# Graph layers on one Trainium2 core: the value mix of the Heads stage in bursts of four quarters in place of two

## The chip, the cores and the metric

One core of a Trainium2 chip runs the whole program as one launch. The metric is the device time of that launch in microseconds (us).

## What is computed

The input is x (8 batches, 1024 nodes, 64 channels) and one adjacency matrix of 1024 x 1024. Four graph layers follow each other, each with a layernorm and a ReLU ahead and a residual sum behind. The change touches the third one, a graph attention with 8 heads; with the output layer of the same kind behind the heads it reads:

```python
def gat_layer(x, graph, W, b):
    h = x @ W
    s = jnp.einsum('bnd,bmd->bnm', h, h) * graph
    s = jnp.where(s == 0.0, NEG_INF, s)
    a = jax.nn.softmax(s, axis=2)
    return jnp.einsum('bnm,bmd->bnd', a, h) + b
heads = jax.vmap(lambda W, b: gat_layer(flow_x, graph, W, b))(Wh, bh)
H, B, N, D = heads.shape
cat = jnp.moveaxis(heads, 0, 2).reshape(B, N, H * D)
x = jax.nn.leaky_relu(cat, negative_slope=0.01)
out = gat_layer(x, graph, W_out, b_out)
return jax.nn.leaky_relu(out, negative_slope=0.01)
```

## The kernel before

The stage `heads` makes 64 passes, one for each of 8 heads of each of 8 batches. A pass p has T = 8 steps j, one for each row tile of 128 nodes; g = 8p + j counts steps through the stage. The engines' streams are written out by hand in program order, and semaphores tie them; nothing reorders them. For one row tile the work goes through the engines in this order:

- TensorE, `scores_by_rows` (L961): six matmuls make the 128 x 1024 scores in one of two PSUM buffers `s_ps`. It stands three steps ahead and waits until VectorE has read the same buffer's last scores.
- VectorE, `multiply` (L991, mult(j) below) by the adjacency, `find_zeros` (L996) and `mask` (L1001), which also takes the row minimum. Its order in a pass is mult(j), mask(j-1), find_zeros(j) for j = 2 to 9, where 8 and 9 are the steps 0 and 1 of the next pass.
- ScalarE, `exponents` (L1014, exp(j)): one step ahead, exp(j+1) in step j.
- TensorE, `turn` (L971): eight 128 x 128 transposes into two PSUM banks `turned`. It waits for exp(j), and for each bank until ScalarE has copied it.
- ScalarE, `keep_turned` (L1024, copy(j)): two copies into one of the two halves of `prob_t`. It stands behind exp(j+1) in ScalarE's order. The half of `prob_t` of steps 0 to 3 and that of 4 to 7 are filled in turn.
- TensorE, `mix_values` (L981): the product of values and one half of `prob_t`, in four quarters that accumulate in `o_ps`. Half 1 of the pass before is mixed in steps 0 to 3, half 0 of this pass in steps 4 to 7. The first quarter waits for the copies of the half and until `o_ps` is read; the last one releases `normalise` and the half of `prob_t` (`av_ok`).
- VectorE, `normalise` (L1333) ahead of mult(3) and mult(7). TensorE, `head_out` (L1109) in steps 0 and 5; ScalarE adds the bias (L1211, L1213) in steps 1 and 7; GpSimd makes the leaky ReLU (L1260). TensorE, `project` (L1116), behind the mix of step 7; ScalarE copies its result (`keep_part`, L1219) and GpSimd adds it up.
- TensorE, `make_v` (L1101 to L1103) in step 2: the keys of the next head; ScalarE and VectorE (`low_v`, L1325) split them.

In two passes of each batch (`turning`) TensorE also transposes the next batch's x in step 3, behind the mix (`turn_x`, L1094); ScalarE splits it in step 4 (L1199, L1200) and VectorE in j = 7 ahead of `normalise` (`low_x`, L1318, L1320), all through the one PSUM bank `misc`.

Of the kernel before, what the change touches and what calls it, by code (L numbers as in the profile page):

```python
# [43 lines left out]
def build_kernel(nc, x, adj, emb, l0_w, l0_b, l1_w, wh, bh, w_out, b_out, l3_w, out):  # L44
# [9 lines left out]
    with ExitStack() as whole:  # L54
# [974 lines left out]
        def heads(proj):  # L1029
# [8 lines left out]
            with ExitStack() as ctx:  # L1038
# [30 lines left out]
                def pairs(eng):  # L1069

                    with eng.Fori(0, LOOPED) as i:
                        yield i, False
                    yield TURNING, True
                    yield H // 2 - 1, False

                def base(b, i, s, turning):
                    start = 3 + PER_BATCH * b
                    if isinstance(i, int):
                        return start + 2 * USES * i + ((USES + 1) * s if turning else 2 * (i > TURNING) + USES * s)
                    return start + 2 * USES * i + USES * s  # L1080

                def late(use, turning):
                    return use + 1 if turning and use > V else use
# [5 lines left out]
                def turn_x(pe, use, k, count):  # L1089

                    pe.wait_ge(batch_ok, count)
                    pe.wait_ge(misc_used, use + 1)
                    for m in range(4):
                        ins = nc.tensor.transpose(misc[:, m * P:(m + 1) * P],  # L1094
                                                  batch_x[:, 4 * k + m].rearrange("p k c -> p (k c)"), ident[:])
                    ins.then_inc(misc_ok, 1)

                def make_v(pe, use, xx, count):
                    pe.wait_ge(m_ok, count)
                    pe.wait_ge(misc_used, use + 1)  # L1100
                    nc.tensor.matmul(misc[:], m_now[:, 0], keys_h[:, xx], start=True, stop=False)  # L1101
                    nc.tensor.matmul(misc[:], m_now[:, 1], keys_h[:, xx], start=False, stop=False)
                    nc.tensor.matmul(misc[:], m_now[:, 0], keys_l[:, xx], start=False, stop=True).then_inc(misc_ok, 1)  # L1103

                def head_out(pe, slot, p, use, half):
                    pe.wait_ge(w_ok, p + 1)
                    pe.wait_ge(att.av_used, 2 * p + half + 1)
                    pe.wait_ge(misc_used, use + 1)
                    nc.tensor.matmul(misc[:], w_now[:, slot, 0:HID], o_norm[:, half], start=True, stop=True)\  # L1109
                        .then_inc(misc_ok, 1)  # L1110

                def project(pe, p, use, w):
                    pe.wait_ge(cat_ok, 2 * p + 2)
                    pe.wait_ge(misc_used, use + 1)
                    for k in range(2):
                        ins = nc.tensor.matmul(misc[k * C:(k + 1) * C, :], w, cat[:, halves(k)], start=True,  # L1116
                                               stop=True, skip_group_check=True)
                    ins.then_inc(misc_ok, 1)
# [10 lines left out]
                @block.sync  # L1129
                def _(sp):  # L1130
                    sp.wait_ge(att.start_ok, 5)
                    sp.wait_ge(zeroed, 2)
                    with sp.Fori(0, PASSES // 2) as i:
                        for s in range(2):
                            p = 2 * i + s
                            spread(sp, 1 - s, 1, 2 * p + 1, 2 * p + 1, p + 1)
                            spread(sp, s, 0, 2 * p + 2, 2 * p + 1, p + 1)
                    p = PASSES
                    spread(sp, 1, 1, 2 * p + 1, 2 * p + 1, p + 1)
                    sp.wait_ge(rows_ok[0], 16 * p + 1)  # L1140
                    sp.wait_ge(rows_ok[1], 16 * p + 16)

                @block.tensor
                def _(pe):
                    for k in range(2):
                        turn_x(pe, k, k, 1)
                    make_v(pe, 2, 0, 1)
                    pe.wait_ge(misc_used, 4)
                    for j in range(3):
                        att.scores_by_rows(pe, 0, 0, j, j)  # L1150
                    pe.wait_ge(att.start_ok, 5)
                    def head_pair(b, c, i, turning, last):

                        for s in range(2):
                            p = H * b + 2 * i + s
                            at = base(b, i, s, turning)
                            xx_next = 1 - c if s and last else c
                            for j in range(T):
                                g = T * p + j
                                if j < 5:  # L1160
                                    att.scores_by_rows(pe, s, c, j + 3, g + 3)
                                else:
                                    if j == 5:
                                        pe.wait_ge(misc_used, at + V + 2)
                                    att.scores_by_rows(pe, 1 - s, xx_next, j - 5, g + 3)
                                att.turn(pe, j, g)
                                for quarter in (j % 4 - 1, j % 4) if j % 2 else ():
                                    if j < 4:
                                        att.mix_values(pe, 1 - s, 1, quarter, 2 * p, T * p - 1)
                                    else:  # L1170
                                        if quarter == 0:
                                            pe.wait_ge(values_ok, p + 1)
                                        att.mix_values(pe, s, 0, quarter, 2 * p + 1, T * p + 3)
                                if j in (0, 5):
                                    head_out(pe, 1 - s, p, at + late(CAT[j // 5], turning), j // 5)
                                elif j == 2:
                                    make_v(pe, at + V, xx_next, p + 2)
                                elif j == 3 and turning:
                                    turn_x(pe, at + V + 1, s, b + 2)
                                if j == 7:  # L1180
                                    project(pe, p, at + late(PROJ, turning), w_now[:, 1 - s, HID + 2:])

                    with pe.Fori(0, B // 2) as pair:
                        for c in range(2):
                            b = 2 * pair + c
                            for i, turning in pairs(pe):
                                head_pair(b, c, i, turning, isinstance(i, int) and i == H // 2 - 1)

                    p, at = PASSES, 3 + PER_BATCH * B
                    for quarter in range(4):  # L1190
                        att.mix_values(pe, 1, 1, quarter, 2 * p, T * p - 1)
                    for half in range(2):
                        head_out(pe, 1, p, at + half, half)
                    project(pe, p, at + 2, w_now[:, 1, HID + 2:])
# [451 lines left out]
```

## Time and profile before

| | |
|---|---|
| median of 3 runs | 2679.48 us (2675.36 to 2680.3) |
| profiled execution | 2676.39 us, span 2674.5 us |
| TensorE matmuls busy | 2447.4 us, 92% of the span |
| VectorE busy | 2213.1 us, 83% |
| ScalarE busy | 1894.1 us, 71% |
| GpSimd busy | 505.8 us, 19% |
| mean granted TensorE clock | 0.966 |

The busy shares are means over all stages. The Heads stage lies from about 480 to 2230 us of the span; in it TensorE and VectorE are both nearly always busy. The ends of matmuls are modelled in the profile, so the starts of TensorE's rows are what to measure by: from one row's start to the next is the time that the first took of the engine. "[0.29 <-PE s_psh L961]" at a row's end is idle time ahead of it and who ended it.

### The profile page before, as it was taken

What the parts mean: (1) busy time and instruction counts of PE and PEld (TensorE: products, weight loads), DVE (VectorE), ACT (ScalarE), POOL (GpSimd) and SP (SyncE); (2) the same over time, 40 slices, a digit from 0 to 9 for tenths busy, and PEclk for the clock granted to TensorE, in tenths of its full rate; (3) what the DMA queues carried; (4) which work ended last, traced back from release to release, by engine and by line L of the source; (5) the groups of instructions that cost most, each with busy time, mean ns of one, the idle gap of its engine ahead of it and who ended that gap; (6) DMA issues with size and microseconds to landing.
All of it is one profiled execution on the core that took longest, in us unless ns stands there. A gap on an engine that the chain in (4) does not pass through costs nothing. (4 is left out here: it accounts for less than half of the span.)

```text
span 2674.5 us, 46837 instructions
## 1 busy us (share of the span) xinstructions
PE 2447.4 (92%) x14347; PEld 1484.9 (56%) x14347; DVE 2213.1 (83%) x3337; ACT 1894.1 (71%) x3505; POOL 505.8 (19%) x553
## 2 busy tenths in 40 slices
PE   4989945899999999999999999999999997999499
PEld 4779934455555555555555555555555553555277
DVE  5245555899999999999999999999999995999722
ACT  4446642687888788887878788878878885777443
POOL 1026610221212111121212121211112121000100
PEclk9989977899999999999999999999999998999799
DMA  4000000011100011011100111010101011000001
GB/s 113 0 17 0 0 0 32 17 20 21 21 21 17 22 20 21 21 21 20 21 21 20 21 22 20 17 26 17 24 17 23 18 21 40 0 0 0 0 0 32
DMA packets 63886, 51.10 MB, mean 19 GB/s; under 512 B 44376, under 2 KB 45920, under 8 KB 63456
## 3 DMA queue, kind: packets, MB, share of 16 engines
q1 hardware_dynamic: 63712, 48.98, 8.5%
q8 instruction: 84, 1.38, 0.2%
q14 instruction: 90, 0.74, 0.1%
HBM read 44.51 MB, written 4.46 MB: 18 GB/s over the span
## 5 line engine op out<-in xcount | busy, mean ns | idle before, releaser
L1014 ACT ACTIVATE scoreh<-scoreh,lowh 128x1024 f32<-128x1024 f32 x513 | 590.9, 1152 | 234.8 <-DVE lowh L1001 213.1
L991 DVE TENSOR_TENSOR scoreh<-s_psh,adjs 128x1024 f32<-128x1024 f32 x514 | 624.1, 1214 | 42.3 <-PE s_psh L961 28.0
L1001 DVE CUSTOM_DVE_ANT_0 scoreh<-scoreh,zeroh 128x1024 f32<-128x1024 f32 x513 | 655.0, 1277 | 0.0
L971 PE MATMUL turnedh<-ident,scoreh 128*128 128x128 f32 x4096 | 562.7, 280 | 16.9 <-ACT prob_th L1024 12.7
L1024 ACT ACTIVATE prob_th<-turnedh 128x512 f32<-128x512 f32 x1024 | 551.4, 592 | 16.2 <-PE turnedh L971 14.3
L971 PEld LDWEIGHTS turnedh<-ident,scoreh 128*128 128x128 f32 x4096 | 439.0, 141 | 210.4 <-issue 134.4
L981 PE MATMUL o_psh<-prob_th,valuesh 128*64 128x512 f32 x2064 | 499.5, 605 | 0.0
L996 DVE TENSOR_SCALAR zeroh<-scoreh 128x1024 f32<-128x1024 f32 x514 | 366.1, 712 | 0.1
L1260 POOL TENSOR_TENSOR cat<-cat,positive 128x512 f32<-128x512 f32 x130 | 166.8, 1283 | 1003.0 <-ACT positive L1213 1003.0
L961 PE MATMUL s_psh<-v_hh,xx_hh 64*128 64x512 f32 x1030 | 259.5, 500 | 11.5 <-issue 8.6
L961 PEld LDWEIGHTS s_psh<-v_hh,xx_hh 64*128 64x128 f32 x1030 | 96.5, 184 | 301.2 <-issue 187.6
L981 PEld LDWEIGHTS o_psh<-prob_th,valuesh 128*64 128x64 f32 x2064 | 125.4, 136 | 191.4 <-issue 190.5
L961 PE MATMUL s_psh<-v_lh,xx_hh 64*128 64x512 f32 x1030 | 206.2, 393 | 0.0
L961 PE MATMUL s_psh<-v_hh,xx_lh 64*128 64x512 f32 x1030 | 206.2, 395 | 0.0
L1109 PE MATMUL misch<-o_norm,w_now 128*128 128x512 f32 x260 | 141.0, 624 | 5.7 <-DVE o_norm L1333 5.7
L392 PE MATMUL turned<-ident,rows 128*128 128x128 f32 x320 | 47.6, 302 | 82.9 <-ACT rows L431 82.9
L699 ACT ACTIVATE scaled<-prod,emb_t 128x128 f32<-128x128 f32 x256 | 73.3, 372 | 68.0 <-PE prod L780 58.9
L961 PEld LDWEIGHTS s_psh<-v_lh,xx_hh 64*128 64x128 f32 x1030 | 98.6, 186 | 22.6
L1014 ACT ACTIVATE scoreo<-scoreo,lowo 128x1024 f32<-128x1024 f32 x65 | 74.8, 1150 | 47.2 <-DVE lowo L1001 46.2
L465 DVE TENSOR_TENSOR cols_l<-turned,cols_h 128x512 fp32r<-128x512 f32 x80 | 51.9, 686 | 60.1 <-ACT cols_h L439 60.1
L961 PEld LDWEIGHTS s_psh<-v_hh,xx_lh 64*128 64x128 f32 x1030 | 98.5, 188 | 0.1
L1014 ACT ACTIVATION_READ_ACCUMULATOR scoreh<-scoreh,lowh 128x1 f32 x513 | 98.0, 191 | 0.0
(212 smaller groups left out, 3831.5 us busy)
## 6 DMA issues: line engine op xcount, KB each, us to landing
rinv_rows<-rinv_line SPq DMA_DIRECT2D x129, 256.0 KB, 3.8
adjs<-in_adj SPq DMA_DIRECT2D x8, 512.0 KB, 7.5
rinv_line<-rinvh SPq DMA_DIRECT2D x129, 2.0 KB, 1.4
res<-in_x SPq DMA_DIRECT2D x8, 256.0 KB, 4.9
res_kept<-res SPq DMA_DIRECT2D x1, 2048.0 KB, 6.3
res_again<-res_kept SPq DMA_DIRECT2D x1, 2048.0 KB, 7.8
out<-res_again SPq DMA_DIRECT2D x8, 256.0 KB, 2.6
w_heads<-in_L_gnn_Wh SPq DMA_DIRECT2D x2, 256.0 KB
```

Source lines behind the costliest of these rows:

```text
L465: nc.vector.tensor_tensor(cols_l[:, u, cs], turned[2 * u + half][:], cols_h[:, u, cs].bitcast(F32), ALU.subtract).then_inc(low_ok, 1)
L699: ins = nc.scalar.activation(scaled[:, pair % 2, half, d - DV], late[half][:, :, d - DV], ACT.Copy, scale=emb_t[:, u, dd:dd + 1])
L961: ins = nc.tensor.matmul(self.s_ps[j % 2][:, half * HN:(half + 1) * HN], x[rows, xx, js], v[rows, slot], start=(n == 0), stop=(n == 2))
L971: ins = nc.tensor.transpose(self.turned[k][:, m * P:(m + 1) * P], self.score[:, j % 4, c:c + P], ident[:])
L981: ins = nc.tensor.matmul(self.o_ps[(m % 2) * C:(m % 2 + 1) * C, :], self.values[:, slot, m, :], self.prob_t[:, half, m, :], start=(m < 2), ...
L991: nc.vector.tensor_tensor(self.score[:, j % 4, :], self.s_ps[j % 2][:], adjs[:, j, :], ALU.mult)\
L996: nc.vector.tensor_scalar(self.zero[:, j % 2, :], self.score[:, j % 4, :], 0.0, -NEG_INF, ALU.is_equal, ALU.mult).then_inc(self.zero_ok, 1)
L1001: nc.vector.tensor_tensor_reduce(self.score[:, j % 4, :], self.score[:, j % 4, :], self.zero[:, j % 2, :], 1.0, 3.0e38, ALU.add, ALU.min, ...
L1014: nc.scalar.activation(self.score[:, j % 4, :], self.score[:, j % 4, :], ACT.Exp, scale=-1.0, bias=self.low[:, slot, j:j + 1], accum_out=s ...
L1024: nc.scalar.activation(self.prob_t[:, j // 4, 4 * k:4 * k + 4, (j % 4) * P:(j % 4 + 1) * P], self.turned[k][:].rearrange("p (m n) -> p m n ...
L1109: nc.tensor.matmul(misc[:], w_now[:, slot, 0:HID], o_norm[:, half], start=True, stop=True)\
L1260: nc.gpsimd.tensor_tensor(cat[:, halves(half)], cat[:, halves(half)], positive[:], ALU.add)\
```

## The change

In TensorE's stream of Heads the quarters of the mix stand in other steps. Before, steps 1 and 5 issue quarters 0 and 1, and steps 3 and 7 quarters 2 and 3; after, steps 3 and 7 issue all four. The streams of VectorE, ScalarE, GpSimd and the DMA queue are the same, and so is the number of matmuls. The two register waits of quarter 0 go with it to steps 3 and 7.

```diff
--- before.py
+++ after.py
@@ -1164,7 +1164,7 @@
                                         pe.wait_ge(misc_used, at + V + 2)
                                     att.scores_by_rows(pe, 1 - s, xx_next, j - 5, g + 3)
                                 att.turn(pe, j, g)
-                                for quarter in (j % 4 - 1, j % 4) if j % 2 else ():
+                                for quarter in range(4) if j % 4 == 3 else ():
                                     if j < 4:
                                         att.mix_values(pe, 1 - s, 1, quarter, 2 * p, T * p - 1)
                                     else:
```

TensorE's stream in the first half of a pass, as a difference: the end of step 1 (the mix went), and the end of step 3 (all four quarters, with the wait of quarter 0 ahead). A quarter is two matmuls of 64 x 512.

```order
 L971 MATMUL turnedh<-ident,scoreh 128x128 x4
-L978 ISA
-L981 MATMUL o_psh<-prob_th,valuesh 64x512 x4
 L956 REGISTER_ALU
 L961 MATMUL s_psh<-v_hh,xx_hh 128x512 x2
```

```order
 L971 MATMUL turnedh<-ident,scoreh 128x128 x4
-L981 MATMUL o_psh<-prob_th,valuesh 64x512 x4
+L978 ISA
+L981 MATMUL o_psh<-prob_th,valuesh 64x512 x8
 L956 REGISTER_ALU
 L961 MATMUL s_psh<-v_hh,xx_hh 128x512 x2
```

The step 2 that stands between these two places is the same in both, and so it now comes before all four quarters.

TensorE's stream at the end of step 7 and the start of the next pass, before: the turn, two quarters, project and the scores of the next pass's step 0.

```order
L968 ISA
L971 MATMUL turnedh<-ident,scoreh 128x128 x4
L968 REGISTER_ALU
L971 MATMUL turnedh<-ident,scoreh 128x128 x4
L981 MATMUL o_psh<-prob_th,valuesh 64x512 x4
L1114 REGISTER_ALU
L1116 MATMUL misch<-cat,w_now 64x512 x2
L956 ISA
L961 MATMUL s_psh<-v_hh,xx_hh 128x512 x2
```

And the same place after, with quarter 0's wait at the burst's head.

```order
L968 ISA
L971 MATMUL turnedh<-ident,scoreh 128x128 x4
L968 REGISTER_ALU
L971 MATMUL turnedh<-ident,scoreh 128x128 x4
L978 REGISTER_ALU
L981 MATMUL o_psh<-prob_th,valuesh 64x512 x8
L1114 REGISTER_ALU
L1116 MATMUL misch<-cat,w_now 64x512 x2
L956 ISA
L961 MATMUL s_psh<-v_hh,xx_hh 128x512 x2
```

Eight matmuls now stand between the turn of step 7 and project, where four stood.

## Rows read from the trace of the kernel before

**Rows 1.** The page's costliest groups: busy and mean ns, then idle and releaser.

```profile
L971 PE MATMUL turnedh<-ident,scoreh 128*128 128x128 f32 x4096 | 562.7, 280 | 16.9 <-ACT prob_th L1024 12.7
...
L1001 DVE CUSTOM_DVE_ANT_0 scoreh<-scoreh,zeroh 128x1024 f32<-128x1024 f32 x513 | 655.0, 1277 | 0.0
```

**Rows 2.** Windows: length, busy (count) of PE, PEld, DVE, ACT, POOL, then clock.

```profile
1203.56:1229.89 26.33, 26.33 (x157) 14.02 (x155) 25.88 (x38) 21.68 (x39) 4.85 (x5) 1.00 0.11 20
1256.22:1312.80 56.58, 54.71 (x320) 28.57 (x318) 54.14 (x79) 45.39 (x82) 11.30 (x12) 1.00 0.11 20
```

**Rows 3.** TensorE's timeline, ordinary passes: start, length, what, idle ahead.

```profile
1207.96 1.94 PE L981 MATMUL o_psh<-prob_th,valuesh 128*64 128x512 f32 x8
1209.83 1.13 PE L1109 MATMUL misch<-o_norm,w_now 128*128 128x512 f32 x2
...
1214.72 1.94 PE L981 MATMUL o_psh<-prob_th,valuesh 128*64 128x512 f32 x8
1216.48 1.03 PE L1116 MATMUL misch<-cat,w_now 128*64 128x512 f32 x4
1217.44 0.50 PE L961 MATMUL s_psh<-v_hh,xx_hh 64*128 64x512 f32 x2
...
1224.90 1.09 PE L971 MATMUL turnedh<-ident,scoreh 128*128 128x128 f32 x8
...
1227.55 1.09 PE L971 MATMUL turnedh<-ident,scoreh 128*128 128x128 f32 x8
...
1237.22 0.50 PE L961 MATMUL s_psh<-v_hh,xx_hh 64*128 64x512 f32 x2
...
1240.03 1.09 PE L971 MATMUL turnedh<-ident,scoreh 128*128 128x128 f32 x8
```

**Rows 4.** VectorE's timeline, ordinary passes: mult(3), mult(5), mult(7), mult(1), mult(3).

```profile
1218.45 1.23 DVE L991 TENSOR_TENSOR scoreh<-s_psh,adjs 128x1024 f32<-128x1024 f32 x1
...
1225.01 1.23 DVE L991 TENSOR_TENSOR scoreh<-s_psh,adjs 128x1024 f32<-128x1024 f32 x1 [0.29 <-PE s_psh L961]
...
1232.24 1.21 DVE L991 TENSOR_TENSOR scoreh<-s_psh,adjs 128x1024 f32<-128x1024 f32 x1
...
1238.23 1.22 DVE L991 TENSOR_TENSOR scoreh<-s_psh,adjs 128x1024 f32<-128x1024 f32 x1 [0.16 <-PE s_psh L961]
...
1244.78 1.23 DVE L991 TENSOR_TENSOR scoreh<-s_psh,adjs 128x1024 f32<-128x1024 f32 x1
```

**Rows 5.** ScalarE's timeline: copy(1), exp(3), exp(7); split and exp(7) of a turning pass.

```profile
1222.62 1.08 ACT L1024 ACTIVATE prob_th<-turnedh 128x512 f32<-128x512 f32 x2
...
1224.15 1.15 ACT L1014 ACTIVATE scoreh<-scoreh,lowh 128x1024 f32<-128x1024 f32 x1
...
1237.50 1.15 ACT L1014 ACTIVATE scoreh<-scoreh,lowh 128x1024 f32<-128x1024 f32 x1 [0.67 <-DVE lowh L1001]
...
1257.66 0.60 ACT L1199 ACTIVATE xx_hh<-misch 128x512 f32 x1 [1.70 <-PE misch L1094]
...
1266.03 1.15 ACT L1014 ACTIVATE scoreh<-scoreh,lowh 128x1024 f32<-128x1024 f32 x1 [0.67 <-DVE lowh L1001]
```

**Rows 6.** VectorE's timeline, turning pass: low_x and what follows it.

```profile
1258.96 0.69 DVE L1318 TENSOR_TENSOR xx_lh<-misch,xx_hh 128x512 f32 x1 [0.92 <-ACT keys_h L1200]
...
1260.17 0.67 DVE L1333 TENSOR_TENSOR o_norm<-o_psh,rinv_rows 128x512 f32<-128x512 f32 x1
```

**Rows 7.** TensorE's timeline, turning pass: turn_x, turn(7), mix.

```profile
1256.77 0.66 PE L1094 MATMUL misch<-ident,batch_x 128*128 128x128 f32 x4
...
1267.81 1.14 PE L971 MATMUL turnedh<-ident,scoreh 128*128 128x128 f32 x8 [0.54 <-ACT prob_th L1024]
1268.88 1.94 PE L981 MATMUL o_psh<-prob_th,valuesh 128*64 128x512 f32 x8
```

**Rows 8.** TensorE's timeline, end of Heads: four quarters in one run.

```profile
2219.76 3.65 PE L981 MATMUL o_psh<-prob_th,valuesh 128*64 128x512 f32 x16
2223.35 1.13 PE L1109 MATMUL misch<-o_norm,w_now 128*128 128x512 f32 x2
```

## The prediction

> **What bounds the kernel now.** The change touches only the Heads stage, so I read the page first for the whole and then one pass of Heads. In the page's list of costly groups the 4096 transposes of Heads' turns waited only 16.9 us in the whole stage, most of it for ScalarE [rows 1]. One ordinary pass takes 26.33 us; in it TensorE is busy for all 26.33 us and VectorE for 25.88 us, at a granted clock of 1.00 [rows 2]. So TensorE sets the pace, and VectorE is only 0.45 us behind it: it waits twice a pass for scores, 0.29 us and 0.16 us [rows 4]. Two "turning" passes, which are two of every eight, take 56.58 us, 28.29 us each, and in such a pass VectorE stands 0.92 us for a ScalarE split before it can do low_x [rows 2, 6].
>
> The timeline then gives the reserves, that is, how long each input had been ready when TensorE came to it. These decide the case. I call the blocks of step j scores(j+3), turn(j) and mix, as in the code; mult(j), exp(j) and copy(j) (keep_turned) are the work on VectorE and ScalarE. TensorE's turn(7) starts at 1240.03 [rows 3]. It needs exp(7), which starts at 1237.50, and then the first copy(6), which stands behind exp(7) on ScalarE and frees the bank [rows 5]. From an exp start to the turn that it releases are 1.78 us where TensorE really waits for it: 1266.03 to 1267.81 [rows 5, 7]. So turn(7) could have started at 1239.28, and the reserve is 0.75 us. For turn(2) the same reading is copy(1) at 1222.62 plus 0.63 us (the 1.78 less the 1.15 of the exp) = 1223.25, against a start at 1224.90: reserve 1.65 us [rows 3, 5].
>
> **The change part by part.** It adds no instruction and removes none. Two quarters go from step 1 to step 3, two from step 5 to step 7. In each half TensorE now wants to do the blocks between the old and new place 1.87 us earlier (a burst of two quarters: 1207.96 to 1209.83 [rows 3]), and then it does four quarters without a break.
>
> *The burst itself.* Four quarters in one run stand at the end of Heads: 2219.76 to 2223.35, 3.59 us, against 2 x 1.87 = 3.74 us [rows 3, 8]. Saved: 0.15 us a burst, 0.30 us a pass, if TensorE still set the pace. That is 64 x 0.30 = 19 us, the gain that the change could have.
>
> The Trainium skill, "TensorE: Matmul & The Clock Gate", section Step-by-step: what each phase is for, says that the drain of one matmul overlaps the next one's fill, so that a stream costs less than its parts apart. The 0.15 us above is that effect as this trace shows it; by it alone the change would be worth 19 us.
>
> *The wait that takes its place.* TensorE wants turn(7) 1.87 us earlier and has 0.75 us of reserve, so it stops there for about 1.1 us. The burst behind it does not get shorter, and behind the burst stand project and scores(3) of the next pass, which VectorE needs. There is then a closed loop of work, and it sets the pace if it is longer than 26.33 us. I add it up from rows of before:
> - VectorE from mult(3) to the release of exp(7): 1218.45 to 1237.50 = 19.05 us, less the 0.29 us wait at mult(5), which goes because scores(5) now come earlier: 18.76 [rows 4, 5].
> - exp(7) to turn(7), over copy(6): 1.78 [rows 5, 7].
> - turn(7) to the first mix: 1267.81 to 1268.88 = 1.07 [rows 7].
> - Four quarters: 3.59, less 0.11 because ahead of project a burst of two takes 1.76 us (1214.72 to 1216.48) and not 1.87: 3.48 [rows 3, 8].
> - project: 1216.48 to 1217.44 = 0.96 [rows 3].
> - scores to the mult that waited for them: 1237.22 to 1238.23 = 1.01 [rows 3, 4].
>
> Sum 27.06 us. The same loop with a burst of two (1.76) is 25.34 us, which is below 26.33 and why it does not bind today. So an ordinary pass grows by 27.06 - 26.33 = 0.73 us: VectorE's small waits at mult(5) and mult(1) go, and one of about 1.2 us ahead of mult(3) comes. 48 passes x 0.73 = 35 us.
>
> Could the scores pass the longer burst? In the rows head_out starts only when the mix ahead of it has had its 1.87 us, and project after its 1.76 [rows 3]; nothing passes. The Trainium skill, "PSUM — Partial Sum Buffer", section Engine vs sequencer instructions, says the same of the chip, that matmuls start and complete in program order; it speaks against the change, since by it the scores bear the burst in full, the +0.73 us of the loop, where passing would leave none of it.
>
> *Turning passes.* In them VectorE also stands for low_x, at the end of the chain exp(3), copy(2), turn(3), burst, turn_x, split, low_x. Counted from the start of project: exp(3) at 1224.15 - 1216.48 = 7.67 [rows 3, 5]; its row shows no idle time ahead, so it doesn't wait for VectorE. Plus 1.78 gives turn(3) at 9.45. TensorE can be there: turn(2) is released at 1222.62 + 0.63 - 1216.48 = 6.77, and turn(3) came 2.65 us after turn(2) (1224.90 to 1227.55), so 9.42. Plus 1.07 and 3.59 gives turn_x at 14.11. Plus 0.89 (1256.77 to 1257.66) and 1.30 (1257.66 to 1258.96) gives low_x at 16.30 [rows 5 to 7]. VectorE has its mult(3) at project + 0.96 + 1.01 = 1.97 and comes to low_x at 1258.96 - 0.92 - 1244.78 - 0.29 = 12.97 us after that, at 14.94 [rows 4, 6]. It waits 1.36 us, and low_x itself takes 1.21 us (1258.96 to 1260.17 [rows 6]). The pass: 27.06 + 1.21 + 1.36 = 29.63, against 28.29: +1.34 us [rows 2]. 16 x 1.34 = 21 us.
>
> *Edits costed at nothing.* The mix no longer in steps 1 and 5 lets head_out(1) and make_v come earlier; their readers on ScalarE (add_bias in step 7, v_part in step 3) keep their places in its order, so nothing starts sooner. mix has to wait for normalise in both forms; in the new one it comes 5 us or more after it (mult(3), right behind the first normalise, starts at 1218.45 and turn(3) at 1227.55 [rows 3, 4]). copy(4) waits for the end of the burst of step 3: its place is behind turn(4), which TensorE does after that burst in any case. If that cover is gone, its cost is in the heavier rival below.
>
> **Sum.** The profiled execution took 2676.39 us (span 2674.5). 35 + 21 = +56 us gives 2732 us. The median of the runs shown, 2679.48, lies 3.1 us above the profiled one; on its scale the forecast is 2735.5, **2736 us**, 2.1% slower.
>
> **The rivals.**
> 1. *Faster: TensorE keeps the pace and the 0.15 us a burst is earned*, 2679 - 19 = 2660 us. For it: TensorE is the bound now, and the saving has a row. Against it: it needs the reserve of turn(7) to be 1.87 us, and it is 0.75. The point of decision is the loop at 26.0 us; it is 27.06 by my sum, so 1 us would have to be wrong in a sum whose terms have rows. Chance 0.05.
> 2. *No change:* the loop is near 26.3 us, because VectorE gets faster in it. For it: the masks take 1.28 us in the mean [rows 1] where a multiply of the same size takes 1.21 [rows 4]; if what draws them out (GpSimd works beside some of them) fell into the new wait, 8 x 0.07 = 0.5 us a pass would come back. Against it: GpSimd's work hangs on ScalarE's copies behind project and head_out, and mult(3) keeps its distance to project, so the two should meet as before; and 0.73 us is needed, more than there is. 2674 to 2685 us, chance 0.04. Part of the effect, 0.2 to 0.5 us a pass, makes the loss 56 - 64 x 0.35 = 34 us, 2713 us: chance 0.13.
> 3. *The forecast:* 2720 to 2755 us, chance 0.63.
> 4. *Slower still: the burst of step 3 binds too.* scores(7) are behind it. By the sum above they start at project + 14.11 and mult(7) could begin at 15.12; VectorE comes there at 1.97 + (1232.24 - 1218.45 - 0.29 = 13.50) = 15.47 [rows 4]. The reserve is only 0.35 us. If ScalarE is 0.8 us later than I have it (it runs without a stop from the part copy to exp(3)), VectorE waits another 0.5 us a pass: 64 x 0.5 = 32 us more, 2768 us. Chance 0.15.
>
> **How the numbers follow.** The time is that of rival 3. About 0.2% (5 us) is what this kernel's measurement can tell from no change. Faster: 0.05 (rival 1). Same: 0.04 (rival 2). Slower: 0.91 (the rest). The range leaves out rivals 1 and 2 and the far part of rival 4: 2706 to 2764 us.
>
> **What would show it.** Right: ordinary passes near 27.0 us, turning ones near 29.6; TensorE waiting in turn(7) for copy(6), 0.5 to 1.1 us a pass, and next to nothing in the burst; VectorE's idle time ahead of multiply up from 0.45 to 1.2 us a pass, once a pass and at mult(3); the low_x wait up from 0.9 to near 1.4; total busy time of every engine as before. Wrong: no TensorE wait at turn(7) (then rival 1), a second VectorE wait at mult(7) (rival 4), masks that got shorter (rival 2), or a granted clock in Heads below 1.00, for which nothing speaks, since the turning passes with their 0.54 us waits show 1.00 too [rows 2, 7].

## The result, and the profile after

The changed kernel takes 2729.25 us, median of 4 runs (2726.47 to 2730.55), against 2679.89 us for the kernel before on the same chip: ratio 1.0179, 95% interval 1.0154 to 1.0205. The profiled execution took 2730.55 us with a span of 2728.8. The forecast was 2736 us, the range 2706 to 2764.

From the first `project` of Heads to the last one (64 intervals between the starts of its rows) the time went from 1717.3 to 1770.3 us, +53.0. The two profiled executions differ by 54.2 us, so nearly the whole loss lies in this stage. It is made of these parts: 40 ordinary passes +18.9 us (26.32 to 26.79 each), 16 turning passes +31.0 us (28.28 to 30.21), 7 passes at a change of batch +2.2 us, and the end +1.0 us. The granted clock has a share in the last three: three of the turning passes had the lower clock for a time, the end had it for longer than before, and of the passes at a change of batch one had it before the change and none after (last section).

The page's groups, which answer to [rows 1] (busy and mean ns, then idle time ahead and its releaser):

```profile
PE 2434.8 (89%) x14347; PEld 1493.5 (55%) x14347; DVE 2206.7 (81%) x3337; ACT 1878.8 (69%) x3505; POOL 477.5 (17%) x553
...
L1001 DVE CUSTOM_DVE_ANT_0 scoreh<-scoreh,zeroh 128x1024 f32<-128x1024 f32 x513 | 656.7, 1280 | 0.0
L971 PE MATMUL turnedh<-ident,scoreh 128*128 128x128 f32 x4096 | 573.6, 283 | 92.8 <-ACT prob_th L1024 88.5
```

The idle time ahead of the transposes went from 16.9 to 92.8 us, and the releaser is ScalarE's copy, as the sum had it. The masks are as long as before (1280 ns, 1277 before).

One ordinary pass and two turning ones by windows, columns as in [rows 2]:

```profile
1212.57:1239.37 26.80, 26.09 (x156) 14.08 (x157) 25.77 (x37) 21.49 (x40) 4.59 (x6) 1.00 0.10 20
1266.16:1298.52 32.36, 29.78 (x160) 15.67 (x161) 27.03 (x40) 22.28 (x42) 4.55 (x6) 0.89 0.09 17
1298.52:1328.50 29.98, 26.94 (x160) 14.49 (x161) 27.25 (x40) 22.66 (x42) 5.75 (x8) 1.00 0.09 19
```

The ordinary pass has 26.80 us, TensorE is busy for 26.09 of them (26.33 of 26.33 before) and VectorE for 25.77. The first turning pass shows a clock of 0.89, of which more below.

TensorE's timeline of one ordinary pass, which answers to [rows 3]:

```profile
1210.60 1.03 PE L1116 MATMUL misch<-cat,w_now 128*64 128x512 f32 x4
...
1217.38 1.14 PE L971 MATMUL turnedh<-ident,scoreh 128*128 128x128 f32 x8 [0.16 <-ACT prob_th L1024]
...
1221.15 3.65 PE L981 MATMUL o_psh<-prob_th,valuesh 128*64 128x512 f32 x16
1224.73 0.50 PE L961 MATMUL s_psh<-v_hh,xx_hh 64*128 64x512 f32 x2
...
1232.85 1.14 PE L971 MATMUL turnedh<-ident,scoreh 128*128 128x128 f32 x8 [0.54 <-ACT prob_th L1024]
1233.92 3.65 PE L981 MATMUL o_psh<-prob_th,valuesh 128*64 128x512 f32 x16
1237.41 1.03 PE L1116 MATMUL misch<-cat,w_now 128*64 128x512 f32 x4
```

Project, turn(2) with a wait of 0.16 us, the first burst of four, turn(7) with a wait of 0.54 us, the second burst and the next project. The first burst takes 3.58 us (1221.15 to 1224.73), close to the 3.59 of the end of Heads, and the one ahead of project 3.49 us (1233.92 to 1237.41), close to the 3.48 of the sum.

VectorE's timeline in the same pass, which answers to [rows 4]: mult(3), find_zeros(5), mult(3) of the next pass; and ScalarE's exp(7):

```profile
1212.57 1.23 DVE L991 TENSOR_TENSOR scoreh<-s_psh,adjs 128x1024 f32<-128x1024 f32 x1 [0.96 <-PE s_psh L961]
...
1221.06 0.68 DVE L996 TENSOR_SCALAR zeroh<-scoreh 128x1024 f32<-128x1024 f32 x1
...
1239.37 1.23 DVE L991 TENSOR_TENSOR scoreh<-s_psh,adjs 128x1024 f32<-128x1024 f32 x1 [0.96 <-PE s_psh L961]
```

```profile
1231.07 1.15 ACT L1014 ACTIVATE scoreh<-scoreh,lowh 128x1024 f32<-128x1024 f32 x1 [0.67 <-DVE lowh L1001]
```

The loop can be read off: mult(3) to exp(7) 18.50, to turn(7) 1.78, to the first mix 1.07, to project 3.49, to the next mult(3) 1.96. Sum 26.80 us, the pass. VectorE's two small waits are gone and one of 0.96 us stands ahead of mult(3). TensorE stands 0.16 and 0.54 us in the pass, where the prediction had about 1.1 us at turn(7) alone.

A turning pass on TensorE and on VectorE, which answer to [rows 6, 7]:

```profile
1264.19 1.03 PE L1116 MATMUL misch<-cat,w_now 128*64 128x512 f32 x4
...
1278.31 0.66 PE L1094 MATMUL misch<-ident,batch_x 128*128 128x128 f32 x4
...
1286.46 1.14 PE L971 MATMUL turnedh<-ident,scoreh 128*128 128x128 f32 x8 [1.65 <-ACT prob_th L1024]
...
1289.34 1.97 PE L971 MATMUL turnedh<-ident,scoreh 128*128 128x128 f32 x8 [0.62 <-ACT prob_th L1024]
1291.24 5.48 PE L981 MATMUL o_psh<-prob_th,valuesh 128*64 128x512 f32 x16
1296.55 1.03 PE L1116 MATMUL misch<-cat,w_now 128*64 128x512 f32 x4
```

```profile
1280.50 0.69 DVE L1318 TENSOR_TENSOR xx_lh<-misch,xx_hh 128x512 f32 x1 [1.64 <-ACT keys_h L1200]
```

From project (1264.19) to low_x (1280.50) are 16.31 us, and the wait of 0.92 us has become one of 1.64. In this pass the burst of four took 5.31 us (1291.24 to 1296.55) and not 3.49.

### The profile page after: what moved, and what is told of

Same layout as the page of the kernel before. It is cut to its first block and busy times, and to the rows that moved or that the text cites. A ratio compares the mean times of both kernels' runs of the same rounds, so it can differ in the third digit from the quotient of the medians.

```text
span 2728.8 us, 46885 instructions
## 1 busy us (share of the span) xinstructions
PE 2434.8 (89%) x14347; PEld 1493.5 (55%) x14347; DVE 2206.7 (81%) x3337; ACT 1878.8 (69%) x3505; POOL 477.5 (17%) x553
## 3 DMA queue, kind: packets, MB, share of 16 engines
q8 instruction: 84, 1.38, 0.2%
## 5 line engine op out<-in xcount | busy, mean ns | idle before, releaser
L1001 DVE CUSTOM_DVE_ANT_0 scoreh<-scoreh,zeroh 128x1024 f32<-128x1024 f32 x513 | 656.7, 1280 | 0.0
L971 PE MATMUL turnedh<-ident,scoreh 128*128 128x128 f32 x4096 | 573.6, 283 | 92.8 <-ACT prob_th L1024 88.5
L981 PE MATMUL o_psh<-prob_th,valuesh 128*64 128x512 f32 x2064 | 475.0, 602 | 0.0
L996 DVE TENSOR_SCALAR zeroh<-scoreh 128x1024 f32<-128x1024 f32 x514 | 355.4, 691 | 0.1
L981 PEld LDWEIGHTS o_psh<-prob_th,valuesh 128*64 128x64 f32 x2064 | 137.8, 137 | 246.3 <-issue 246.3
L1109 PE MATMUL misch<-o_norm,w_now 128*128 128x512 f32 x260 | 134.8, 601 | 2.0 <-DVE o_norm L1333 2.0
L1219 ACT ACTIVATE part<-misch 128x512 f32<-128x512 f32 x65 | 38.8, 598 | 134.0 <-PE misch L1116 134.0
L1333 DVE TENSOR_TENSOR o_norm<-o_psh,rinv_rows 128x512 f32<-128x512 f32 x130 | 89.0, 684 | 21.0 <-PE o_psh L981 10.8
```

What stands on the lines that cost most here:

```text
L971: ins = nc.tensor.transpose(self.turned[k][:, m * P:(m + 1) * P], self.score[:, j % 4, c:c + P], ident[:])
L981: ins = nc.tensor.matmul(self.o_ps[(m % 2) * C:(m % 2 + 1) * C, :], self.values[:, slot, m, :], self.prob_t[:, half, m, :], start=(m < 2), ...
L996: nc.vector.tensor_scalar(self.zero[:, j % 2, :], self.score[:, j % 4, :], 0.0, -NEG_INF, ALU.is_equal, ALU.mult).then_inc(self.zero_ok, 1)
L1001: nc.vector.tensor_tensor_reduce(self.score[:, j % 4, :], self.score[:, j % 4, :], self.zero[:, j % 2, :], 1.0, 3.0e38, ALU.add, ALU.min, ...
L1333: nc.vector.tensor_tensor(o_norm[:, half].rearrange("p (n j) -> p n j", j=4), att.o_ps[:].rearrange("p (j n) -> p n j", j=4), rinv_rows[:, ...
```

## Experiments

All were compared with the kernel before on the same chip. The two numbers for passes are means over the 40 ordinary and the 16 turning passes of the profiled execution (26.32 and 28.28 us before, 26.79 and 30.21 in the changed kernel).

| run | median us | ratio to before (95%) | ordinary | turning |
|---|---|---|---|---|
| first_half | 2698.10 | 1.0073 (1.0059 to 1.0087) | 26.49 | 28.44 |
| second_half | 2755.96 | 1.0283 (1.0267 to 1.0298) | 27.35 | 29.66 |
| one_and_three | 2696.21 | 1.0063 (1.0050 to 1.0077) | 26.47 | 28.97 |
| single_quarters | 2721.56 | 1.0161 (1.0147 to 1.0175) | 26.99 | 28.94 |
| after_extra | 2726.28 | 1.0163 (1.0149 to 1.0177) | 26.79 | 29.83 |
| before_extra | 2702.91 | 1.0080 (1.0066 to 1.0094) | 26.76 | 28.28 |
| cast_late | 2730.00 | 1.0189 (1.0174 to 1.0205) | 26.78 | 29.98 |
| cast_twice | 2733.94 | 1.0203 (1.0190 to 1.0216) | 26.97 | 29.91 |
| make_v_ahead | 2697.61 | 1.0061 (1.0049 to 1.0074) | 26.49 | 28.44 |
| first_short_bias | 2682.47 | 1.0009 (1.0000 to 1.0017) | 26.26 | 28.16 |
| after_short_bias | 2713.62 | 1.0125 (1.0110 to 1.0140) | 26.57 | 29.92 |
| bias_late_first | 2736.93 | 1.0205 (1.0191 to 1.0219) | 27.16 | 29.07 |

### Each burst alone

```diff
-                                for quarter in range(4) if j % 4 == 3 else ():
+                                for quarter in {3: range(4), 5: (0, 1), 7: (2, 3)}.get(j, ()):
```

> Only the first half of a pass is changed: all four quarters in step 3; steps 5 and 7 keep two each. Theory L (one closed loop sets the pace of the changed kernel: VectorE to exp(7), copy(6), turn(7), the burst of step 7, project, scores(3)): the burst ahead of project is 1.76 us again, the loop is 25.1 to 25.3 us and doesn't bind, TensorE sets the pace and has one visit of the mix less: ordinary pass 26.33 - 0.15 = 26.18 us, turning pass 28.29 + 0.16 (low_x at project + 16.30 where it was 16.14). Sum -7 + 3 = -5 us, near 2675 us. Rival R (each burst of four costs about half of the 49 us, by holding up the scores behind it): near 2705 us, and a VectorE wait at mult(7).

```diff
-                                for quarter in range(4) if j % 4 == 3 else ():
+                                for quarter in {1: (0, 1), 3: (2, 3), 7: range(4)}.get(j, ()):
```

> Only the second half of a pass is changed: two quarters in steps 1 and 3 as before, all four in step 7. Theory L: the loop has the whole burst, and two things that both bursts together took away come back: VectorE's 0.29 us wait at mult(5) and the find_zeros of 0.88 us beside GpSimd's cast. Project to mult(5) 8.53, to exp(7) 12.49, then 1.78, 1.07 and 3.48: ordinary pass 27.35 us. Turning: project to low_x 16.14, to exp(7) 7.07, then 6.33: 29.54 us. 48 x 1.02 + 16 x 1.25 = +69 us, near 2749 us, so MORE than the full change costs. Rival R: about half of the full change's cost, near 2705 us.

second_half came out as the loop said: 27.35 us a pass, to the hundredth, and the burst of step 7 alone costs more (77 us) than both bursts together. The total, 2755.96 us, is 7 us above the expected 2749: 13 us of the loss lie in the seven passes at a change of batch, 11 of them in three passes in which the granted clock fell, which it did in one of these three before. Ordinary passes alone, which had a clock of 1.00, still decide: +1.03 us here, +0.47 with both bursts. VectorE's timeline of second_half shows the wait at mult(3) and, what the full change had taken away, the 0.29 us at mult(5):

```profile
1223.82 1.23 DVE L991 TENSOR_TENSOR scoreh<-s_psh,adjs 128x1024 f32<-128x1024 f32 x1 [0.96 <-PE s_psh L961]
...
1230.38 1.22 DVE L991 TENSOR_TENSOR scoreh<-s_psh,adjs 128x1024 f32<-128x1024 f32 x1 [0.28 <-PE s_psh L961]
...
1251.16 1.23 DVE L991 TENSOR_TENSOR scoreh<-s_psh,adjs 128x1024 f32<-128x1024 f32 x1 [0.96 <-PE s_psh L961]
```

That settles the loop against a cost per burst.

first_half was not as expected: 26.49 us an ordinary pass where 26.18 stood in the sum, +19 us where -5 was forecast. Of the 17.7 us in Heads, 7 are in the ordinary passes, 3 in the turning ones and 8 in the seven passes at a change of batch. The trace accounts for a good part of the 8: four of the seven kept a clock of 1.00 and grew by 0.7 to 0.8 us each, 3.0 in all, and 4.6 us are in two passes whose mean clock was 0.89 and 0.94 where it was 1.00 before. In the full change the same four grew by 0.9 to 1.2 us each, 4.2 in all; the other three kept the clock, and one of them, which had a clock of 0.94 before, became 2.0 us shorter. That is its +2. TensorE's timeline of first_half gives the cause of the first part (project, turn(2), project):

```profile
1226.03 1.03 PE L1116 MATMUL misch<-cat,w_now 128*64 128x512 f32 x4
...
1232.81 1.14 PE L971 MATMUL turnedh<-ident,scoreh 128*128 128x128 f32 x8 [0.16 <-ACT prob_th L1024]
...
1252.51 1.03 PE L1116 MATMUL misch<-cat,w_now 128*64 128x512 f32 x4
```

TensorE waits 0.16 us at turn(2) for copy(1). From project to turn(2) are 6.78 us (6.77 in the prediction's working) and from there to the next project, without any stop, 19.70: 26.48. That is a second closed loop: project, part copy, exp(1), copy(0), add_bias, exp(2), copy(1), turn(2), and TensorE's stream back to project.

### Where the loop begins to bind

```diff
-                                for quarter in range(4) if j % 4 == 3 else ():
+                                for quarter in {3: range(4), 5: (0,), 7: (1, 2, 3)}.get(j, ()):
```

> First half as in the change (four in step 3); second half one quarter in step 5 and three in step 7. Theory L has a threshold: the loop is 26.80 - 0.86 = 25.94 us, under TensorE's own 26.18, so ordinary passes take 26.18 us. Only turning passes, where VectorE is the bound, grow: 28.29 + 0.16 + 0.86 = 29.3. Sum -7 + 16 = +9 us, near 2689 us, all of it in the 16 turning passes. Rival P (the loss grows in proportion to the quarters ahead of project): halfway between first_half and the full change, near 2702 us, with ordinary passes near 26.5 us.

There is a threshold. It shows in the passes and not in the total, where +9 us were forecast and +17.5 came: ordinary passes have 26.47 us where 26.18 stood in the sum, turning ones 28.97 where 29.3 stood. With two quarters ahead of project an ordinary pass has 26.49 us, with three 26.47, with four 26.79. A proportional cost would have given 26.64 for three. (26.18 was too low for the reason just told.) Turning passes, where TensorE waited at turn(7) already before the change, grow by 0.5 us with the third quarter and by another 0.9 to 1.2 with the fourth.

```diff
-                                for quarter in range(4) if j % 4 == 3 else ():
+                                for quarter in {0: (0,), 1: (1,), 2: (2,), 3: (3,), 5: (0, 1), 7: (2, 3)}.get(j, ()):
```

> The other way: one quarter in each of steps 0, 1, 2 and 3 for the first half, two and two in the second half as before. TensorE visits the mix six times a pass, not four. If a visit costs 0.15 us of TensorE's time as 3.59 against 2 x 1.87 us said, and TensorE sets the pace, an ordinary pass takes 26.33 + 0.30 = 26.63 us, and the whole +14 us in the ordinary ones and up to 5 in the turning ones, near 2697 us. If a visit costs nothing: 2680 us, 26.33 us a pass.

The direction holds and the size is off by two: +0.67 us a pass, not +0.30. TensorE is busy without a gap in it, so it is TensorE's own time. The window of one pass and the first rows of its timeline:

```profile
1214.21:1241.18 26.97, 26.97 (x156) 13.87 (x157) 26.15 (x38) 21.38 (x40) 4.75 (x5) 1.00 0.10 20
```

```profile
1215.12 1.08 PE L981 MATMUL o_psh<-prob_th,valuesh 128*64 128x512 f32 x4
1216.13 0.50 PE L961 MATMUL s_psh<-v_hh,xx_hh 64*128 64x512 f32 x2
...
1217.02 1.09 PE L971 MATMUL turnedh<-ident,scoreh 128*128 128x128 f32 x8
1218.04 1.08 PE L981 MATMUL o_psh<-prob_th,valuesh 128*64 128x512 f32 x4
```

A lone quarter takes 1.01 us (1215.12 to 1216.13), so four take 4.04 against 3.74 in two pairs: the 0.30. The rest is the neighbours: turn(0) and turn(2), which took about 0.93 and 0.85 us right ahead of head_out and make_v, take 1.02 (1217.02 to 1218.04) ahead of a quarter, and head_out takes 1.06 behind a quarter and 0.95 behind turn(0). These neighbours are 0.37 us of the 0.67.

### Has TensorE time to spare in the changed kernel?

The same edit went into both kernels:

```diff
-                                att.turn(pe, j, g)
+                                att.turn(pe, j, g, extra=(j == 6))
...
-                    for m in range(4):
+                    for m in (0, 1, 2, 3) * (2 if extra and k == 0 else 1):
```

> The changed kernel with 0.51 us more work on TensorE: in step 6 the first four transposes of the turn are done twice (the same data into the same bank, before it is released). Theory L: in an ordinary pass TensorE comes to turn(7) 0.54 us before copy(6) lets it go, so the extra work fits into that wait: 26.79 to 26.85 us a pass and 2729 to 2734 us. Rival T (TensorE is still the bound, as its busy share says): +0.51 us a pass, 64 x 0.51 = +33 us, 2762 us.

> The kernel before with the same 0.51 us of extra transposes in step 6. It never waits at turn(7) in ordinary passes, so both theories say +0.51 us there, 26.84 us; turning passes have a 0.5 us wait at turn(7) that takes it up. 48 x 0.51 = +25 us, near 2704 us. If this one too came out at +0, the extra work would be free everywhere and the run of the changed kernel would say nothing.

before_extra pays 0.44 us an ordinary pass and nothing in turning ones. after_extra pays nothing anywhere: 26.79 us. Its timeline on TensorE has the longer turn(6) with 12 transposes, and turn(7) behind it, whose row shows no wait:

```profile
1229.18 1.53 PE L971 MATMUL turnedh<-ident,scoreh 128*128 128x128 f32 x12
...
1231.70 1.15 PE L971 MATMUL turnedh<-ident,scoreh 128*128 128x128 f32 x8
```

The extra transposes take 0.44 us (the pass of before_extra grew by that much), and the wait at turn(7) shrank by as much: in an ordinary pass it was 0.54 us and is about 0.11, too short for the row to show it. So TensorE, still the busiest engine of the page (2434.8 us, 89% of the span), has that time free in each pass of the changed kernel. after_extra is even 6 us shorter than the changed kernel in its turning passes (29.83 for 30.21 us); see the clock below.

### The 0.27 us that the sum had too much

The loop's term from mult(3) to exp(7) measured 18.50 us, not 18.76. Of VectorE's instructions in it one is clearly shorter: find_zeros(5) takes 0.68 us, where its median before was 0.88. In the kernel before, GpSimd's cast of m_now started 0.36 us ahead of it:

```profile
1226.93 0.70 POOL L1301 CAST m_now<-m_pair 128x256 fp32r x1 [3.90 <-PE misch L1103]
```

```profile
1227.29 0.88 DVE L996 TENSOR_SCALAR zeroh<-scoreh 128x1024 f32<-128x1024 f32 x1
```

Since make_v comes earlier in the changed kernel, so does the cast (at 1219.45, 1.61 us ahead of the find_zeros(5) shown above, and over by then).

```diff
                                         wait_apart(pool, misc_ok, at + V + 1)
+                                        wait_apart(pool, att.masked_ok, T * p + 5)
```

> The changed kernel, but GpSimd holds its cast of m_now back until mask(4) is done, so that it runs beside find_zeros(5) again as in the kernel before. Theory M: the 0.27 us by which the loop came out shorter than the sum is mostly that cast: find_zeros(5) goes from 0.68 back to 0.88 us, and ordinary passes from 26.79 to 26.99 us; turning passes hardly change, since VectorE waits for low_x right behind it. 48 x 0.2 = +10 us, near 2739 us. Rival: the cast's place has nothing to do with it; 2729 us, 26.79 us.

Nothing moved: 26.78 us. GpSimd's and VectorE's timelines of cast_late show why the test missed:

```profile
1218.79 0.64 POOL L1302 CAST m_now<-m_pair 128x256 fp32r x1 [4.19 <-DVE lowh L1001]
```

```profile
1218.49 0.68 DVE L996 TENSOR_SCALAR zeroh<-scoreh 128x1024 f32<-128x1024 f32 x1
```

The cast starts 0.30 us behind find_zeros(5). find_zeros keeps its 0.68 us, and the cast takes 0.64 where it took 0.40 in the changed kernel. So side by side is not enough. In the next run GpSimd waits for mult(5) and casts twice, first into a tile that nobody reads (its declaration is left out of the cut):

```diff
                                         wait_apart(pool, misc_ok, at + V + 1)
+                                        wait_apart(pool, att.s_used, T * p + 8)
+                                        nc.gpsimd.tensor_copy(m_spare[:, s, 0], m_pair[:, (2 * i + s + 2) % H])
```

> cast_late put GpSimd's cast 0.30 us BEHIND the start of find_zeros(5), and find_zeros stayed at 0.68 us while the cast grew from 0.40 to 0.64. In the kernel before, the cast started 0.36 us AHEAD of find_zeros(5), and that took 0.88. Theory O (who starts first goes on, the other one waits): here GpSimd waits for mult(5) and casts twice in a row (once into a tile that nobody reads), so that a cast is under way when find_zeros(5) starts: find_zeros(5) takes 0.8 us or more, and the ordinary pass of the changed kernel grows from 26.79 to 26.9 to 27.05 us; 2734 to 2742 us. Rival: the 0.88 has another cause; find_zeros 0.68 us, 26.79 us.

```profile
1225.26 1.16 POOL L1303 CAST m_spare<-m_pair 128x256 fp32r x1 [3.06 <-DVE scoreh L991]
1226.37 0.86 POOL L1304 CAST m_now<-m_pair 128x256 fp32r x1
```

```profile
1226.10 0.87 DVE L996 TENSOR_SCALAR zeroh<-scoreh 128x1024 f32<-128x1024 f32 x1
```

The first cast is under way when find_zeros(5) starts at 1226.10, find_zeros takes 0.87 us, and the ordinary pass 26.97: +0.18 us. The loop passes a delay on VectorE on in full, and in these runs find_zeros pays only where GpSimd was first. second_half, in which make_v and the cast kept their old places, has its find_zeros(5) at 0.88 us too. Of the 0.26 us that the loop came out shorter, 0.20 is this instruction; the rest has no one row. The Trainium skill, "SBUF — State Buffer", section Who interferes with whom, has this as "Issue order, not op shape, decides who blocks", for GpSimd and those VectorE operations that take the port pair which the two share; the two runs (0.68 behind, 0.87 ahead) agree.

### The second loop

```diff
+                                if j == 2:
+                                    make_v(pe, at + V, xx_next, p + 2)
                                 att.turn(pe, j, g)
...
-                                elif j == 2:
-                                    make_v(pe, at + V, xx_next, p + 2)
```

> first_half (four quarters in step 3, two and two in the second half), and in step 2 make_v stands ahead of turn(2), not behind it. Theory S: TensorE waits at turn(2) for copy(1) because it comes there at project + 6.6 and the bank is free at 6.78; with the 0.88 us of make_v ahead it comes at 7.4 and doesn't wait. What is left is TensorE's own work with one visit of the mix less: 26.18 to 26.30 us an ordinary pass, against 26.31 in the kernel before; turning passes 28.3 to 28.6. In all 2672 to 2684 us, at best 6 us faster than the kernel before. If first_half loses its time elsewhere: 26.48 us a pass, 2698 us.

The wait at turn(2) went, and the pass stayed at 26.49 us. The timeline on TensorE (project, make_v, turn(2), turn(3)):

```profile
1199.79 1.03 PE L1116 MATMUL misch<-cat,w_now 128*64 128x512 f32 x4
...
1206.34 0.50 PE L1101 MATMUL misch<-keys_h,m_now 128*128 128x512 f32 x1
...
1207.15 1.04 PE L971 MATMUL turnedh<-ident,scoreh 128*128 128x128 f32 x8
...
1209.25 1.14 PE L971 MATMUL turnedh<-ident,scoreh 128*128 128x128 f32 x8 [0.18 <-ACT prob_th L1024]
```

Now turn(3) waits for copy(2), 9.46 us after project. The bound at turn(3) from the prediction, project + 9.45, lies right behind the one at turn(2), so with one opened the other holds. The next two take ScalarE's work out instead, first in first_half and then in the changed kernel. They leave out the ReLU part of add_bias for half 0, so positive isn't made for these rows (the memset of positive at the start is left out of the cut):

```diff
-                    nc.scalar.activation(cat[:, halves(half)], misc[:], ACT.Identity, bias=w_now[:, slot, HID:HID + 1],
...
+                    ins = nc.scalar.activation(cat[:, halves(half)], misc[:], ACT.Identity,
...
+                    if not half:
+                        ins.then_inc(misc_used, 1)
+                        return
```

> first_half with part of ScalarE's work left out: add_bias of half 0 makes only cat, not positive (so the ReLU part of those rows is not computed), which takes 0.57 us out of the chain project, part, exp(1), copy(0), add_bias, exp(2), copy(1), turn(2). Theory S: the TensorE wait of 0.16 us at turn(2) goes, and the pass falls from 26.48 to TensorE's own 26.2 to 26.3 us; 2680 to 2690 us. Rival: ScalarE is not on the path of first_half; 26.48 us, 2698 us.

> The changed kernel with the same part of add_bias left out. Theory L: the loop that sets its pace runs over VectorE, exp(7) and copy(6), and add_bias of half 0 is not in it: the pass stays at 26.79 us and the wait at turn(2) turns into a longer one at turn(7); 2725 to 2730 us. If it falls with first_short_bias, the change's cost is the ScalarE chain and not the loop.

first_short_bias falls from 26.49 to 26.26 us a pass, and no row of TensorE in an ordinary one shows a wait. The edit shortens a mask on VectorE too (see below), but VectorE has 0.85 us to spare in a pass of first_half, where it waits that long for the scores of mult(1). So ScalarE's chain is what holds first_half.

after_short_bias was expected to stay at 26.79 and fell to 26.57, which its expectation had named as the sign of the ScalarE chain. The rows say otherwise. They are mult(3) on VectorE and exp(7) on ScalarE:

```profile
1208.89 1.23 DVE L991 TENSOR_TENSOR scoreh<-s_psh,adjs 128x1024 f32<-128x1024 f32 x1 [0.96 <-PE s_psh L961]
```

```profile
1227.22 1.15 ACT L1014 ACTIVATE scoreh<-scoreh,lowh 128x1024 f32<-128x1024 f32 x1 [0.67 <-DVE lowh L1001]
```

From mult(3) to exp(7) are 18.33 us, 0.17 less than in the changed kernel, the wait ahead of mult(3) is still 0.96 us, and the one at turn(7) is still there (0.55 us), so the same loop sets the pace and has become shorter in its VectorE part. With add_bias shorter, GpSimd's leaky add starts earlier and is as good as done when mask(3) starts, which takes 1.21 us for 1.38. GpSimd's leaky add and VectorE's mask(3) of the changed kernel:

```profile
1215.87 1.30 POOL L1260 TENSOR_TENSOR cat<-cat,positive 128x512 f32<-128x512 f32 x1 [1.76 <-ACT positive L1213]
```

```profile
1216.87 1.38 DVE L1001 CUSTOM_DVE_ANT_0 scoreh<-scoreh,zeroh 128x1024 f32<-128x1024 f32 x1
```

And of this run:

```profile
1211.61 1.68 POOL L1263 TENSOR_TENSOR cat<-cat,positive 128x512 f32<-128x512 f32 x1 [1.18 <-ACT cat L1211]
```

```profile
1213.19 1.21 DVE L1001 CUSTOM_DVE_ANT_0 scoreh<-scoreh,zeroh 128x1024 f32<-128x1024 f32 x1
```

So the edit reached the loop through GpSimd, and add_bias itself is not in it. That is read from the rows; no run shortens add_bias and keeps GpSimd in its place.

```diff
-                                    if j in (1, 7):
+                                    if j in (2, 7):
                                         add_bias(a, 1 - s, p, at + late(CAT[j // 7], turning), j // 7)
```

> The kernel with only the first burst (first_half) plus one edit on ScalarE: add_bias of half 0 stands in step 2, behind copy(1), and not in step 1 ahead of exp(2). Theory S: first_half takes 26.48 us a pass because a second loop binds: project, part copy, exp(1), copy(0), add_bias, exp(2), copy(1), turn(2) (6.78 us), and then TensorE without a stop from turn(2) to project (19.70 us). With add_bias out of it turn(2) is free 1.16 us sooner, and TensorE's own work is left: 26.18 to 26.25 us a pass; against the kernel before -4 to -7 us in ordinary passes, +3 in turning ones, up to +5 where the batch changes: 2673 to 2681 us. Rival U: the two moved quarters cost first_half its time in another way (the scores of step 4 behind the burst): 26.48 us a pass stays, 2698 us.

This one made it worse, 27.16 us a pass. The turn(2) wait went, but make_v needs the bank that add_bias frees and waits 0.41 us for it, and turn(3) waits 0.28 us for the copies behind it. It says nothing for or against either theory; it moved the wait by a step.

## Why the prediction was right, and what in it was not

**The bound and the reserves: right.** turn(7) had 0.75 us of reserve, 1.87 was asked for, and TensorE now waits there, 0.54 us and not the 1.1 us forecast, since the loop is shorter and 0.16 us are spent at turn(2). **The new loop: right in its parts, 0.26 us too long in one.** 1.78, 1.07, 3.49, and 1.96 us stand in the trace as in the sum; the term mult(3) to exp(7), 18.76, measured 18.50. second_half, which keeps GpSimd's cast where it was, took the 27.35 us that the same sum gives with the 0.29 us wait at mult(5) left in.

**"Edits costed at nothing": wrong, and it is the step behind that 0.26.** I listed make_v's readers on ScalarE and wrote that nothing starts sooner. GpSimd reads its release too: the cast moved away from find_zeros(5). cast_twice gives 0.18 us of it back. So 48 passes were put at +0.73 us, 35 us in all. The 40 ordinary ones have +0.47, and with the seven passes at a change of batch and the end they come to 22 us.

**Turning passes: forecast +1.34 us, measured +1.93.** The chain to low_x was right (16.30 against 16.31 us after project). VectorE comes to it 0.28 us sooner for the reason just told and waits 1.64, not 1.36, which changes nothing in the sum. What was missing: the second pass of a pair takes 0.26 us more than the first (29.96 against 29.70), and my 29.63 was one for the first set against a mean of both; and three of the sixteen had the lower clock, 0.38 us in the mean over all sixteen. So these passes cost 31 us where 21 were forecast. That the whole comes so close, 56 us forecast and 53 in Heads, is luck: 13 us too much in one term and 10 too little in the other, 6 of them from a clock that the prediction had ruled out.

**The reserve at turn(2): read and not used.** The text had 1.65 us of reserve against 1.87 asked for, and 6.77 for the release. That is a wait of 0.2 us, in the trace 0.16, and a loop of 26.48 us. For the forecast it is hidden behind the longer one; for rival 1 it is not.

**Rival 1 (faster) was priced too high.** Its 19 us supposed that TensorE would run at 26.0 us a pass once the loop of step 7 is out. first_half shows that half of the change can't earn its 0.15 us. Even with ScalarE's chain shortened it earned less: first_short_bias has 26.26 us against 26.32, 0.06 us, as scores(6) and turn(3) ahead of the burst take 0.96 and 1.07 us where they took 0.92 and 1.02. The prediction calls the 0.15 us the overlap of drain and fill; the runs show what visits cost and not why. **Rival 2** was in part what happened, with another cause: not the masks but find_zeros. **Rival 4** did not come: there is no wait at mult(7) in ordinary passes; its reserve, put at 0.35 us, held.

**The clock: wrong.** I wrote that nothing speaks for a granted clock below 1.00 in Heads, and made it a sign of being wrong. It came in 3 of 16 turning passes, and the trace of before had it already: in the pass from 916.60 to 947.60 us the mean clock is 0.94.

## What to carry to other kernels

Where two engines are both near 100% busy, don't cost a reordering by busy time: list for each wait how long its input had been ready, compare that reserve with how much earlier the instruction will be asked for, and where it falls short add up the closed loop through all engines; the longest one is the new period, and shares of it that are spare on the "busiest" engine are free. The loop has a threshold (the third quarter ahead of project cost ordinary passes nothing, the fourth 0.3 us a pass), so try half of a change and the other half apart: here the halves cost 19 and 77 us and the whole 49. Compare passes of one kind at the same granted clock before comparing the totals. When an instruction moves, go through every engine that waits for its semaphore, also those off the path.

## What the runs showed of the hardware

- **Granted clock.** In the changed kernel's Heads stage the granted clock fell to the lower of its two levels (1.2 GHz) in 3 of 16 turning passes, and again at the end of the stage; the one shown above, by windows (columns as before):

```profile
1266.16:1288.00 21.84, 19.88 (x123) 11.61 (x125) 20.20 (x29) 16.36 (x31) 3.12 (x4) 1.00 0.13 25
1288.00:1296.00 8.00, 7.38 (x28) 3.17 (x26) 6.13 (x10) 5.03 (x10) 1.27 (x1) 0.57 0.00 1
1296.00:1298.52 2.52, 2.52 (x15) 0.89 (x12) 0.69 (x2) 0.89 (x2) 0.15 (x1) 1.00 0.01 0
```

The 8 us from 1288 on have a mean clock of 0.57, and the burst took 5.31 us. Ahead of the fall TensorE had waited 1.65 us at turn(6); the 0.62 us at turn(7) come behind its start. All three are the first pass of a pair. The other five first passes had the same wait at turn(6), 1.63 to 1.65 us, and kept the clock, so the wait does not decide it alone; the eight second ones waited 1.51 to 1.53 us and kept it too. With the extra transposes (after_extra) there was no fall in Heads at all, in cast_late, cast_twice and after_short_bias again in 2 or 3 turning passes. One profiled execution each is too little to call that shown. The three falls of the changed kernel cost 0.84 to 2.65 us each.
- **Granted clock at a change of batch.** One such pass of before and one of first_half, by windows:

```profile
916.60:947.60 31.00, 27.91 (x158) 15.22 (x156) 27.80 (x39) 22.01 (x40) 5.48 (x5) 0.94 0.10 20
```

```profile
1362.35:1394.27 31.92, 29.20 (x157) 15.79 (x155) 27.20 (x39) 21.91 (x40) 5.22 (x5) 0.89 0.09 19
```

Of the seven passes at a change of batch the clock fell in one before, in three of first_half and of second_half, and in none of the changed kernel. Where it fell TensorE had just stood 2.7 to 3.3 us ahead of scores; two such passes of before stood 2.7 and 2.8 us and kept the clock, and in the changed kernel the same three passes stood 1.5 to 1.8 us.
- **Changing over on TensorE.** A mix burst of 16 matmul instructions takes 3.59 us, two of 8 take 3.74, four of 4 take 4.04: on the burst's own rows every visit costs 0.15 us more than its share. On the pass it is not one price, as the neighbours change too: two visits more cost 0.67 us (single_quarters), one less saved 0.06 (first_short_bias).
- **Two casts in a row on GpSimd** beside VectorE's mask and find_zeros took 1.16 and 0.86 us, where the one of the changed kernel took 0.40 and the one of the kernel before 0.70.
